# A decoder layer without a setup phase: weights are split between the first tiles, two bias rows move into the attention loop

## The chip, the cores and the metric

One core of a Trainium2 chip runs the kernel. The metric is the device time of one execution in microseconds (us); the median of three runs stands below, and one further execution was profiled.

## The reference

x has 2 x 1024 rows of 512. Three blocks are added to x in turn, each on the layer norm of what came before:

```python
x = x + attn(ln(x))      # 16 heads of 32, q and k scaled to length 1, a window of +-16, every second row
x = x + xattn(ln(x))     # one head of 512 against 2048 context rows, softmax, no scaling
x = x + ffn(ln(x))       # silu(gate) * up, hidden 1536, integer weights / 127
# attn:  q, k, v = split(x @ qkv_w.T + qkv_b);  out @ out_w.T + out_b
# xattn: q = x @ Wq + bq;  k = ctx @ Wk + bk;  scores = q @ k.T
```

The kernel multiplies `Wq` and `Wk` once (`wp`, the merged query weights), so that no keys are projected; `bq` and `bk` then enter as a column `bqp`, a row `wqb_row` and one number `bqbk`. The bias of the values goes through the output weights into `ob_row`.

## The kernel before

The rows are taken apart by even and odd, as the window asks, into four sequences `s` of 512 rows, each of four tiles of 128. The 16 heads stand in four groups `g`, in two pairs `p`. A matrix product in the wanted precision takes three matmuls: every operand is split into a high part, which ACT (ScalarE) copies into the matmul type, and a low part, which DVE (VectorE) subtracts (`three`, line 166).

`attention_phase` (line 204) has two blocks, each with a program per engine, and a barrier between them. The first block (lines 278 to 391) is the setup. SP issues all loads: `wq`, `wk`, four small loads of bias columns, `wo`, the 3 MB of `wqkv`, two bias rows, then three tiles of x. ACT and DVE split the four weights into high and low parts. PE (TensorE) computes, in this order, the row `wqb` (line 373, eight plain matmuls on `wide`, the bias columns broadcast to 128), the product `wp` (48 matmuls), the number `bqbk` (line 383), the column `bqp` (line 387, 32 matmuls of one column) and the row `ob` (line 391). DVE copies the results out.

The second block starts with sequence 0: `spread1` (statistics, DVE), `root1` (POOL), `norm1` (ACT) and `transposes` (PE) for each tile of x; `turned` splits the transposed tile; `project_qk` and `project_v` follow, four tiles each. `qk_tile` (line 801, DVE) adds the bias, `squares` (line 631, ACT) and `square_sums` (line 807, DVE) lead to the lengths, a chain of thirteen small steps on DVE (`lengths`, lines 816 to 838, ending with `rnrm`), `scale_units` (POOL) applies them, and `heads` (line 1005) transposes the scaled heads for the first `scores` (line 1022).

Then each sequence runs 16 slots `n`, four per group: scores of the next slot, `exp` (ACT), `mask` (POOL, line 531), `weighted` (PE, lines 1036 and 1040). The projections of the second pair fill slots 0 to 7, those of the next sequence the slots from 4 on; in slot 4 stand the lengths of the second pair, in slots 5 and 6 its scaling on POOL, in slots 6 and 7 its head transposes, in slots 5 to 8 the scaling of the first group's output. From sequence 1 on, the output projection, the second norm and the merged query of the sequence before are added. The cross attention and the feed-forward follow.

All order is by hand: each engine runs its list from top to bottom. Small matmul results go through a ring of four banks (`work`); `ring_uses` (line 67) lists every use in order, and a use waits until the one four places before is read (`take`). The lengths also take a bank there, four places ahead of the fourth value tile.

Of the kernel before, what the change touches and what calls it, by code (L numbers as in the profile page):

```python
# [20 lines left out]
P = 128  # L21
NB = 2
T = 2048
D = 512
# [42 lines left out]
def ring_uses():  # L67
# [136 lines left out]
def attention_phase(nc, ctx, plan, sem, score, ident, mhalf, wait_pad, q_const, work, ring, links,  # L204
# [11 lines left out]
    over = Plan(nc, plan.at)  # L216
    qk = sb("qk", [P, 2, ST, 2 * P])
    v = sb("v", [P, HG, ST, P])
    qbd_h = sb("qbd_h", [P, 2, 2, SEQ], F32R)
# [4 lines left out]
    sq = sb("sq", [P, PC])  # L224
    rsum = sb("rsum", [P, SEQ])
    o_sc = sb("o_sc", [P, SEQ])
    wo_h = sb("wo_h", [P, DK, D], F32R)
# [11 lines left out]
    over_xn = Plan(nc, plan.at)  # L239
    xn = sb("xn", [P, 2, D])  # L240
    xs = sb("xs", [P, ST, D])
# [20 lines left out]
    raw = over.put("w_raw", [P, DK, 2 * PW])  # L262
    raw_o = over.put("wo_raw", [P, DK, D])
    raw_q = over.put("wq_raw", [P, DK, D])
    raw_k = over.put("wk_raw", [P, DK, D])
    q_h = over_ot.put("wq_h", [P, DK, D], F32R)
    q_l = over_ot.put("wq_l", [P, DK, D], F32R)
    cols = over.put("cols", [P, 3, DK])
    wide = over_xn.put("wide", [P, 2, DK, P])
    k_h = over_x2t.put("wk_h", [P, DK, D], F32R)  # L270
    k_l = over_x2t.put("wk_l", [P, DK, D], F32R)
    w_landed = [sem(f"w_landed{i}") for i in range(5)]
    rows_landed = sem("rows_landed")
    set_hi = sem("set_hi")
    set_lo = sem("set_lo")
    wide_ready = sem("wide_ready")
    consts = sem("consts")
    bias_ready = sem("bias_ready")
    bias_read = sem("bias_read")
# [4 lines left out]
    with nc.Block() as block:  # L284
        @block.sync
        def _(sp):
            sp.dma_start(raw_q[:], wq_t.rearrange("(k p) n -> p k n", p=P)).then_inc(w_landed[0], 16)
            sp.dma_start(raw_k[:], wk_t.rearrange("(k p) n -> p k n", p=P)).then_inc(w_landed[1], 16)
            sp.dma_start(cols[:, 0, :], bq.rearrange("(k p) -> p k", p=P),
                         allow_slow_non_contiguous=True).then_inc(w_landed[4], 16)  # L290
            sp.dma_start(cols[:, 1, :], bk.rearrange("(k p) -> p k", p=P),
                         allow_slow_non_contiguous=True).then_inc(w_landed[4], 16)

            for r in range(2):
                sp.dma_start(cols[:, 2, 2 * r:2 * r + 2], qkv_b_v[r, PC:PW].rearrange("(g p) -> p g", p=P),
                             allow_slow_non_contiguous=True).then_inc(w_landed[4], 16)
            sp.dma_start(raw_o[:], wo_t.rearrange("(k p) n -> p k n", p=P)).then_inc(w_landed[2], 16)
            sp.dma_start(raw[:], wqkv_t.rearrange("(k p) n -> p k n", p=P)).then_inc(w_landed[3], 16)
            sp.dma_start(qkb_row[:], qkv_b_v[:, 0:PC].partition_broadcast(P)).then_inc(rows_landed, 16)
            sp.dma_start(ob_row[:], out_b.partition_broadcast(P)).then_inc(rows_landed, 16)  # L300
            for t in range(3):
                sp.dma_start(x_in[:, t, :], x_v[0][:, t, :]).then_inc(xin_landed[t], 16)
            sp.wait_ge(rows_landed, 32)

        @block.gpsimd
        def _(pool):
            nc.gpsimd.memset(ident[:], 0.0).then_inc(consts, 1)
            nc.gpsimd.memset(band[:], 1.0).then_inc(consts, 1)
            nc.gpsimd.memset(mhalf[:], -0.5).then_inc(consts, 1)
            nc.gpsimd.memset(ones[:], 1.0).then_inc(consts, 1)  # L310
            nc.gpsimd.memset(hmask[:], 0.0).then_inc(consts, 1)
            pool.wait_ge(consts, 5)
            for h in range(HPG):
                nc.gpsimd.memset(hmask[DH * h:DH * h + DH, h % 2:h % 2 + 1], 1.0).then_inc(consts, 1)
            pool.wait_ge(consts, 5 + HPG)
            nc.gpsimd.affine_select(out=ident[:], in_=ident[:], compare_op=ALU.not_equal, fill=1.0,
                                    base=0, pattern=[[-1, P]], channel_multiplier=1).then_inc(consts, 1)

            nc.gpsimd.affine_select(out=band[:], in_=band[:], compare_op=ALU.is_ge, fill=0.0,
                                    base=0, pattern=[[1, WIN]], channel_multiplier=-1).then_inc(consts, 1)  # L320
            pool.wait_ge(consts, 7 + HPG)
            nc.gpsimd.affine_select(out=band[:], in_=band[:], compare_op=ALU.is_ge, fill=0.0,
                                    base=2 * HALO, pattern=[[-1, WIN]], channel_multiplier=1)\
                .then_inc(consts, 1)

        sets = ((raw_q, q_h, q_l, 0), (raw_k, k_h, k_l, 1), (raw_o, wo_h, wo_l, 2),
                (raw, wqkv_h, wqkv_l, 3))

        @block.scalar
        def _(act):  # L330
            for src, hi, lo, n in sets[:2]:
                act.wait_ge(w_landed[n], 16)
                nc.scalar.copy(hi[:], src[:]).then_inc(set_hi, 1)
            act.wait_ge(w_landed[2], 16)
            nc.scalar.copy(wo_h[:], raw_o[:]).then_inc(set_hi, 1)
            act.wait_ge(w_landed[3], 16)
            for k in range(DK):
                nc.scalar.copy(wqkv_h[:, k].rearrange("p g n -> p (g n)"), raw[:, k, :]).then_inc(set_hi, 1)
            for m in range(DK):
                act.wait_ge(prod_ready, m + 1)  # L340
                nc.scalar.copy(wp_h[:, m, :], score[:, m, :]).then_inc(prod_hi, 1)

        @block.vector
        def _(dve):
            dve.wait_ge(w_landed[4], 64)
            nc.vector.tensor_copy(wide[:], cols[:, 1:3, :].unsqueeze(3).to_broadcast([P, 2, DK, P]))\
                .then_inc(wide_ready, 1)
            for n, (src, hi, lo, _) in enumerate(sets[:3]):
                dve.wait_ge(set_hi, n + 1)
                nc.vector.tensor_tensor(lo[:], src[:], hi[:].bitcast(F32), ALU.subtract).then_inc(set_lo, 1)  # L350
            for k in range(DK):
                dve.wait_ge(set_hi, 4 + k)
                nc.vector.tensor_tensor(wqkv_l[:, k].rearrange("p g n -> p (g n)"), raw[:, k, :],
                                        wqkv_h[:, k].rearrange("p g n -> p (g n)").bitcast(F32),
                                        ALU.subtract).then_inc(set_lo, 1)
            for m in range(DK):
                dve.wait_ge(prod_hi, m + 1)
                nc.vector.tensor_tensor(wp_l[:, m, :], score[:, m, :], wp_h[:, m, :].bitcast(F32),
                                        ALU.subtract).then_inc(prod_lo, 1)
            dve.wait_ge(bias_ready, 1)  # L360
            dve.wait_ge(rows_landed, 32)
            nc.vector.tensor_copy(wqb_row[:], work[:, 0, :]).then_inc(bias_read, 1)
            nc.vector.tensor_copy(bqp[:], work[:, 1, 0:DK]).then_inc(bias_read, 1)
            nc.vector.tensor_copy(bqbk[:], work[:, 2, 0:1]).then_inc(bias_read, 1)
            nc.vector.tensor_tensor(ob_row[:], work[:, 3, :], ob_row[:], ALU.add).then_inc(bias_read, 1)

        @block.tensor
        def _(pe):
            pe.wait_ge(wide_ready, 1)
            pe.wait_ge(w_landed[0], 16)  # L370
            pe.wait_ge(w_landed[1], 16)
            for e in range(DK):
                nc.tensor.matmul(work[:, 0, :], wide[:, 0, e, :], raw_q[:, e, :],
                                 start=e == 0, stop=e == DK - 1)
            pe.wait_ge(set_lo, 2)
            for m in range(DK):
                for e in range(DK):
                    last = three(nc.tensor, score[:, m, :], q_h[:, e, P * m:P * m + P],
                                 q_l[:, e, P * m:P * m + P], k_h[:, e, :], k_l[:, e, :],
                                 e == 0, e == DK - 1)  # L380
                last.then_inc(prod_ready, 1)
            for e in range(DK):
                nc.tensor.matmul(work[:, 2, 0:1], wide[:, 0, e, :], cols[:, 0, e:e + 1],
                                 start=e == 0, stop=e == DK - 1)
# [68 lines left out]
    with nc.Block() as block:  # L453
        @block.sync
        def _(sp):
# [15 lines left out]
            for k in range(3, ST + 3):  # L471
                next_tile(k)
# [27 lines left out]
        def _(pool):  # L500
# [51 lines left out]
            for t in range(ST):  # L552
                root1(0, t)
# [1453 lines left out]
```

## Time and profile before

| | before |
|---|---|
| median of three runs, us | 1288.94 (1286.3 to 1292.53) |
| profiled execution, us | 1290.29 |
| its span, first to last instruction, us | 1288.6 |
| PE busy, us | 1231.7 |
| DVE, ACT, POOL busy, us | 550.4, 417.4, 235.2 |
| mean granted PE clock | 0.985 |

PE's clock has two levels, 1.2 and 2.4 GHz; the granted clock is told as a share of the higher. PE's busy times overlap, since a matmul starts before the one before is out; the distance between two starts tells the pace. The profiled execution took 1.35 us more than the median.

### The profile page before, as it was taken

Reading aid. Unit: us, or ns where it says so; the run is one execution under the profiler, and the core shown is the slowest. Engines: PE = TensorE matmul, PEld = TensorE weight load, DVE = VectorE, ACT = ScalarE, POOL = GpSimd, SP = SyncE. Lnnn points to the kernel's source line nnn. Section 1 sums busy time; section 2 is a strip of 40 time slices with the busy share of each in tenths; the row PEclk is TensorE's granted clock in tenths of the full one; section 3 lists DMA queues with packets and bytes.
Section 4 is the critical chain, followed back from the end, with each engine's and each line's share of the span. In section 5 each row is a group of like instructions: output and inputs, shape, how many; then the busy total and the mean of one; then the engine's idle time right before and its main releaser. Section 6 shows DMA issues by size and latency. Waiting matters only on the chain.

```text
span 1288.6 us, 17224 instructions
## 1 busy us (share of the span) xinstructions
PE 1231.7 (96%) x6888; PEld 995.0 (77%) x6888; DVE 550.4 (43%) x1046; ACT 417.4 (32%) x756; POOL 235.2 (18%) x230
## 2 busy tenths in 40 slices
PE   6889999999988999999899999999999999999998
PEld 4567777777766778888788888877888888888887
DVE  5446666685564452323454332335443123123112
ACT  4245454454353342322343222233331112111111
POOL 0146765654653000000000000000000000000000
PEclk9889999999988999999999999999999999999999
DMA  6200020201054251110250111041421001000000
GB/s 245 65 9 26 4 63 1 75 34 59 9 156 156 77 193 33 33 33 25 74 168 28 34 33 33 16 139 58 122 74 66 1 1 35 30 0 18 16 1 33
DMA packets 47813, 73.31 MB, mean 57 GB/s; under 512 B 4225, under 2 KB 16513, under 8 KB 47745
## 3 DMA queue, kind: packets, MB, share of 16 engines
q1 hardware_dynamic: 43392, 63.98, 15.2%
q10 hardware_dynamic: 4352, 8.39, 2.0%
q8 instruction: 47, 0.77, 0.3%
q14 instruction: 22, 0.17, 0.0%
HBM read 55.58 MB, written 16.78 MB: 56 GB/s over the span
## 4 chain that ended last, share of the span: by engine, by line
PE 78%; DVE 6%; issue 5%; POOL 3%; ACT 3%; DMA 1%; ACTq 0%; POOLq 0%; DVEq 0%
PE work L168 13%; PE work L170 12%; PE work L169 12%; PE score L168 11%; PE score L170 10%; PE score L169 10%; PE score L1022 2%; PE work L1568 2%; PE score L1036 1%; DVE rsum L855 1%; PE work L1005 1%; PE score L1040 1%; POOL xs L550 1%; POOL probs L531 1%; PE work L1531 1%
## 5 line engine op out<-in xcount | busy, mean ns | idle before, releaser
L168 PE MATMUL score<-fxt_h,w_hl 128*128 128x512 f32 x384 | 149.6, 390 | 0.8 <-DVE fxt_l L1830 0.8
L170 PE MATMUL score<-fxt_h,w_hl 128*128 128x512 f32 x384 | 149.4, 389 | 0.0
L169 PE MATMUL score<-fxt_l,w_hl 128*128 128x512 f32 x384 | 149.4, 389 | 0.0
L1850 DVE SCALAR_TENSOR_TENSOR hid<-score,gate 128x512 f32<-128x512 f32 x48 | 33.2, 692 | 236.6 <-ACT gate L1779 236.6
L1462 DVE TENSOR_TENSOR pt_l<-work,pt_h 128x512 fp32r<-128x512 f32 x64 | 44.0, 691 | 198.3 <-ACT pt_h L1363 198.3
L1779 ACT ACTIVATE gate<-score 128x512 f32<-128x512 f32 x48 | 28.7, 598 | 265.9 <-PE score L170 265.8
L168 PE MATMUL score<-ct_h,x_q_h 128*128 128x512 f32 x256 | 104.1, 407 | 3.4 <-DVE x_q_l L1411 3.1
L531 POOL TENSOR_TENSOR probs<-probs,band 128x544 f32<-128x544 f32 (+1 forms) x64 | 89.4, 1398 | 77.3 <-ACT probs L652 77.2
L168 PE MATMUL work<-cn_h,pt_h 128*128 128x512 f32 x256 | 102.7, 401 | 0.0
L170 PE MATMUL score<-ct_h,x_q_l 128*128 128x512 f32 x256 | 100.8, 394 | 0.0
L169 PE MATMUL score<-ct_l,x_q_h 128*128 128x512 f32 x256 | 100.2, 391 | 0.0
L170 PE MATMUL work<-cn_h,pt_l 128*128 128x512 f32 x256 | 100.0, 391 | 0.0
L169 PE MATMUL work<-cn_l,pt_h 128*128 128x512 f32 x256 | 99.8, 390 | 0.0
L168 PE MATMUL work<-wqkv_h,xt_h 128*128 128x512 f32 (+1 forms) x256 | 93.9, 367 | 2.0 <-DVE rnrm L838 1.9
L1312 POOL TENSOR_TENSOR xr<-xr,bv_row 128x512 f32<-128x512 f32 x16 | 21.3, 1331 | 405.4 <-DMA xr<-x_scratch 405.4
L1363 ACT CAST pt_h<-work 128x512 fp32r<-128x512 f32 x64 | 37.4, 587 | 177.7 <-PE work L1568 177.7
L169 PE MATMUL work<-wqkv_l,xt_h 128*128 128x512 f32 (+1 forms) x256 | 87.5, 342 | 0.0
L170 PE MATMUL work<-wqkv_h,xt_l 128*128 128x512 f32 (+1 forms) x256 | 87.4, 342 | 0.0
L168 PEld LDWEIGHTS score<-fxt_h,w_hl 128*128 128x128 f32 x384 | 72.1, 188 | 16.1 <-issue 1.2
L170 PEld LDWEIGHTS score<-fxt_h,w_hl 128*128 128x128 f32 x384 | 72.1, 188 | 15.1
L169 PEld LDWEIGHTS score<-fxt_l,w_hl 128*128 128x128 f32 x384 | 72.1, 188 | 14.8
L168 PE MATMUL work<-w_hl,hid_h 128*128 128x512 f32 x192 | 75.5, 393 | 0.9 <-DVE xr L1453 0.8
(182 smaller groups left out, 2497.4 us busy)
## 6 DMA issues: line engine op xcount, KB each, us to landing
x_stage<-in_ctx_n SPq DMA_DIRECT2D x16, 512.0 KB, 5.2
x_stage<-in_ctx_n ACTq DMA_DIRECT2D x16, 512.0 KB, 3.7
x_in<-in_x SPq DMA_DIRECT2D x16, 256.0 KB, 2.7
xs<-in_x SPq DMA_DIRECT2D x4, 1024.0 KB, 5.2
x_scratch<-xs SPq DMA_DIRECT2D x4, 1024.0 KB, 4.6
qp_scratch<-xs SPq DMA_DIRECT2D x4, 1024.0 KB, 4.5
x_q_raw<-qp_scratch SPq DMA_DIRECT2D x16, 256.0 KB, 2.8
xr<-x_scratch SPq DMA_DIRECT2D x16, 256.0 KB, 2.7
```

The costliest lines, as they stand in the source:

```text
L168: pe.matmul(out, hi_s, hi_m, start=first, stop=False)
L169: pe.matmul(out, hi_s, lo_m, start=False, stop=False)
L170: return pe.matmul(out, lo_s, hi_m, start=False, stop=last)
L531: PL.tensor_tensor(probs[:, n % 2, :, 0:w], probs[:, n % 2, :, 0:w], band[:, c0:c0 + w].unsqueeze(1).to_broadcast([P, HPG, w]), ALU.mult). ...
L550: PL.tensor_tensor(xs[:, t, :], xs[:, t, :], ob_row[:], ALU.add).then_inc(xb_done, 1)
L1022: last = PE.matmul(out[a], kt[r, g % 2, c], qt[r, g % 2, :, lo:lo + w], start=first_mm, stop=last_mm)
L1312: nc.gpsimd.tensor_tensor(xr[:, par, :], xr[:, par, :], bv_row[:], ALU.add).then_inc(xb_done, 1)
L1363: nc.scalar.copy(pt_h[:, 4 * c:4 * c + 4, :], work[:, c % 2, :].rearrange("p (k q) -> p k q", q=P)).then_inc(pth_done, 1)
L1462: V.tensor_tensor(pt_l[:, 4 * c:4 * c + 4, :], work[:, c % 2, :].rearrange("p (k q) -> p k q", q=P), pt_h[:, 4 * c:4 * c + 4, :].bitcast(F ...
L1568: last = PE.transpose(work[:, c % 2, P * k:P * k + P], pr[:, 512 * c + P * k:512 * c + P * k + P], ident[:])
L1779: nc.scalar.activation(gate[:, f % 2, :], score[:, 2 * (f % 2), :], ACT.Silu, scale=WSCALE)\
L1850: V.scalar_tensor_tensor(hid[:], score[:, 2 * (f % 2) + 1, :], WSCALE, gate[:, f % 2, :], ALU.mult, ALU.mult).then_inc(hid_done, 1)
```

## The change

The first block goes. Its work is placed in the second, by hand:

- SP loads three tiles of x first, then the weights of pair 0 in four pieces, the bias row of queries and keys, the weights of pair 1 in four pieces, the fourth tile of x (it waits for the first norm), then `wq`, `wk`, the columns, `wo`, the output bias. The load of `xs` waits for the low part of `wo`.
- ACT splits parts 0 to 7 (`wqkv`), then `wq` and `wk`, between the first norms, turns and squares (`part_hi`); DVE has the low parts (`part_lo`) between the same steps. `wide` is now split too, in slot 2, and `wo` in slot 5, both of sequence 0.
- PE waits for the first four low parts ahead of the first projection. The product and the bias columns stand behind the fourth value tile and ahead of the first head transposes. The two rows are computed in slots 4 and 8 of sequence 0, in banks of the ring, now with three matmuls per step.
- Buffers are placed so that raw weights lie where nothing is in use yet.

```diff
+    yield ("bq",)
     yield from (("kt", 0, 0), ("qt", 0, 0), ("kt", 0, 1), ("qt", 0, 1))
...
+            if not s and n in (4, 8):
+                yield ("wqb",) if n == 4 else ("ob",)
...
# SP
+            for t in range(3):
+                sp.dma_start(x_in[:, t, :], x_v[0][:, t, :]).then_inc(xin_landed[t], 16)
+            for k in range(DK):
+                sp.dma_start(raw[:, 0, k, :], wqkv_v[:, 0, k, :]).then_inc(wqkv_landed[0][k], 16)
+            sp.dma_start(qkb_row[:], qkv_b_v[:, 0:PC].partition_broadcast(P)).then_inc(qkb_landed, 16)
+            for k in range(DK):
+                sp.dma_start(raw[:, 1, k, :], wqkv_v[:, 1, k, :]).then_inc(wqkv_landed[1][k], 16)
+            next_tile(3)
...
+                if not s:
+                    sp.wait_ge(set_lo, WO + 1)
+                    sp.dma_start(xs[:], x_v[0]).then_inc(xs_landed, 16)
# ACT
             norm1(0, 0)
             norm1(0, 1)
+            part_hi(0)
+            part_hi(1)
             turned("x", 0, 0, xt_h, x_hi)
+            part_hi(2)
+            part_hi(3)
             norm1(0, 2)
             turned("x", 0, 1, xt_h, x_hi)
             norm1(0, 3)
+            part_hi(4)
+            part_hi(5)
             squares(0, 0, 0)
             turned("x", 0, 2, xt_h, x_hi)
+            part_hi(6)
+            part_hi(7)
             squares(0, 0, 1)
             turned("x", 0, 3, xt_h, x_hi)
+            part_hi(WQ)
             squares(0, 0, 2)
+            part_hi(WK)
             squares(0, 0, 3)
...
+                    if not s and n in (2, 5):
+                        part_hi(WIDE if n == 2 else WO)
# DVE
+            part_lo(0)
+            part_lo(1)
+            turned("x", 0, 0, xt_h, xt_l, x_hi)
+            part_lo(2)
+            part_lo(3)
             spread1(0, 2)
+            turned("x", 0, 1, xt_h, xt_l, x_hi)
             spread1(0, 3)
+            part_lo(4)
+            part_lo(5)
+            dve.wait_ge(qkb_landed, 16)
             qk_tile(0, 0, 0)
             turned("x", 0, 2, xt_h, xt_l, x_hi)
             square_sums(0, 0, 0)
+            part_lo(6)
+            part_lo(7)
             qk_tile(0, 0, 1)
             turned("x", 0, 3, xt_h, xt_l, x_hi)
             square_sums(0, 0, 1)
+            dve.wait_ge(cols_landed, 64)
+            V.tensor_copy(wide[:], cols[:, 1:3, :].unsqueeze(3).to_broadcast([P, 2, DK, P])).then_inc(wide_ready, 1)
+            part_lo(WQ)
             qk_tile(0, 0, 2)
             square_sums(0, 0, 2)
+            part_lo(WK)
             qk_tile(0, 0, 3)
             square_sums(0, 0, 3)
             lengths(0, 0)
...
+                    if not s and n == 2:
+                        part_lo(WIDE)
+                    if not s and n == 4:
+                        wait_filled(dve, ("wqb",))
+                        V.tensor_copy(wqb_row[:], bank(("wqb",))).then_inc(dve_freed, 1)
+                    if not s and n == 5:
+                        part_lo(WO)
# PE
             for t in range(ST):
                 project_v(0, 0, t)
+            pe.wait_ge(set_lo, WK + 1)
+            for m in range(DK):
+                for e in range(DK):
+                    last = three(PE, score[:, m, :], q_h[:, e, P * m:P * m + P], q_l[:, e, P * m:P * m + P],
+                                 k_h[:, e, :], k_l[:, e, :], e == 0, e == DK - 1)
+                last.then_inc(prod_ready, 1)
+            bias_columns()
             heads(0, 0)
             heads(0, 1)
...
+                    if not s and n == 4:
+                        pe.wait_ge(set_lo, WIDE + 1)
+                        bias_row(("wqb",), 0, q_h, q_l)
+                    if not s and n == 8:
+                        pe.wait_ge(set_lo, WO + 1)
+                        bias_row(("ob",), 1, wo_h, wo_l)
```

## Rows read from the trace of the kernel before

**Rows 1.** The page, busy time of the engines: us, share of the span, instructions

```profile
PE 1231.7 (96%) x6888; PEld 995.0 (77%) x6888; DVE 550.4 (43%) x1046; ACT 417.4 (32%) x756; POOL 235.2 (18%) x230
```

**Rows 2.** Timeline, setup: start us, duration us, engine, line, operation, out<-in

```profile
0.81 0.44 SPq L287 DMA_DIRECT2D wq_raw<-in_wq_t  x1
...
10.57 0.70 DVE L346 COPY wide<-cols 128x1024 f32<-128x1024 f32 x1 [10.57 <-DMA cols<-in_qkv_b]
...
11.32 5.82 PE L373 MATMUL work<-wq_raw,wide 128*128 128x512 f32 x8 [11.32 <-DVE wide L346]
...
27.91 0.95 PE L383 MATMUL work<-cols,wide 128*128 128x1 f32 x8
...
28.72 3.71 PE L387 MATMUL work<-cols,wk_raw 128*128 128x1 f32 x32
...
32.29 5.38 PE L391 MATMUL work<-wo_raw,wide 128*128 128x512 f32 x8
```

**Rows 3.** Groups of instructions of the setup: total us, mean ns | idle before

```profile
L353 DVE TENSOR_TENSOR wqkv_l<-w_raw,wqkv_h 128x1536 fp32r<-128x1536 f32 x4 | 6.8, 1752 | 4.0 <-ACT wqkv_h L338 4.0
...
L338 ACT CAST wqkv_h<-w_raw 128x1536 fp32r<-128x1536 f32 x4 | 5.6, 1477 | 5.7 <-DMA w_raw<-in_wqkv_t 5.7
...
L350 DVE TENSOR_TENSOR wk_l<-wk_raw,wk_h 128x2048 fp32r<-128x2048 f32 x1 | 2.3, 2285 | 0.0
...
L333 ACT CAST wk_h<-wk_raw 128x2048 fp32r<-128x2048 f32 x1 | 1.9, 1901 | 1.2 <-DMA wk_raw<-in_wk_t 1.2
```

**Rows 4.** The chain of waits, 39 to 73 us: start us, duration us, what

```profile
39.54 0.64 DVE stats L774
...
42.66 0.68 ACT xn L603
43.38 0.57 ACT xt_h L624
...
59.23 0.70 DVE qk L801
59.95 0.64 ACT sq L631
...
61.42 0.24 DVE work L816
...
64.81 0.57 DVE rnrm L838
...
67.42 1.98 PE work L1005 x8
...
72.19 0.66 PE score L1022 x6
```

**Rows 5.** Who waited for whom, 39 to 75 us: us in total, times, longest

```profile
PE work L168 <- DVE rnrm L838: 1.9, 1, 1.9
```

**Rows 6.** Stretches: length, busy us by engine, granted clock, DMA share, GB/s

```profile
22.00:23.00 1.00, 1.00 (x6) 0.82 (x5) 1.00 (x1) 1.00 (x1) 0.00 (x0) 1.00 1.05 385
33.00:34.00 1.00, 1.00 (x3) 0.48 (x2) 0.00 (x0) 0.00 (x0) 0.00 (x0) 0.50 0.00 0
46.00:48.00 2.00, 2.00 (x6) 1.52 (x6) 0.92 (x4) 0.61 (x1) 0.82 (x2) 0.50 0.38 141
50.00:60.00 10.00, 10.00 (x54) 8.46 (x53) 6.02 (x9) 2.89 (x6) 0.00 (x0) 1.00 0.03 11
```

**Rows 7.** DMA issues: operation, count, KB each, us from issue to landing

```profile
x_in<-in_x SPq DMA_DIRECT2D x16, 256.0 KB, 2.7
...
wq_raw<-in_wq_t SPq DMA_DIRECT2D x1, 1024.0 KB, 5.6
```

**Rows 8.** Timeline of PE, slots 6 and 8 of the first sequence

```profile
100.41 1.09 PE L1005 MATMUL work<-ident,qk 128*128 128x128 f32 x8 [0.98 <-POOL qk L525]
...
112.22 0.44 PE L1036 MATMUL score<-probs,v 128*32 128x136 f32 x8 [0.44 <-ACT o_sc L661]
```

**Rows 9.** Timeline of DVE, slot 6 of the first sequence

```profile
102.17 0.63 DVE L844 TENSOR_TENSOR kt_l<-work,kt_h 128x512 fp32r<-128x512 f32 x1
```

More of the change, by code:

```diff
@@ L215, in attention_phase @@
     qkb_row = sb("qkb_row", [P, 2, PC])
-    over = Plan(nc, plan.at)
     qk = sb("qk", [P, 2, ST, 2 * P])
     v = sb("v", [P, HG, ST, P])
+    over = Plan(nc, plan.at)
     qbd_h = sb("qbd_h", [P, 2, 2, SEQ], F32R)
@@ L283, in attention_phase @@
     qkv_b_v = qkv_b.rearrange("(r n) -> r n", r=2)
[L284 to L384, printed above, removed]
-            for m in range(DK):
-                for e in range(DK):
-                    nc.tensor.matmul(work[:, 1, m:m + 1], raw_k[:, e, P * m:P * m + P],
-                                     cols[:, 0, e:e + 1], start=e == 0, stop=e == DK - 1)
-            pe.wait_ge(w_landed[2], 16)
-            for e in range(DK):
-                last = nc.tensor.matmul(work[:, 3, :], wide[:, 1, e, :], raw_o[:, e, :],
-                                        start=e == 0, stop=e == DK - 1)
-            last.then_inc(bias_ready, 1)
@@ L395, in attention_phase @@
+    wqkv_v = wqkv_t.rearrange("(k p) (g n) -> p g k n", p=P, g=2)
+    parts = [(raw[:, p, k, :], wqkv_h[:, k, p, :], wqkv_l[:, k, p, :], wqkv_landed[p][k], 16)
+             for p in range(2) for k in range(DK)]
+    parts += [(raw_q[:], q_h[:], q_l[:], w_landed[0], 16), (raw_k[:], k_h[:], k_l[:], w_landed[1], 16),
+              (wide[:], wide_h[:], wide_l[:], wide_ready, 1), (raw_o[:], wo_h[:], wo_l[:], w_landed[2], 16)]
+    WQ, WK, WIDE, WO = 2 * DK, 2 * DK + 1, 2 * DK + 2, 2 * DK + 3
     scb, o_bank, r_bank = score[:, 0:2, :], score[:, 2, :], score[:, 3, :]
@@ L501, in _, with constants @@
             PL = nc.gpsimd
+            def constants(pool):
+                PL.memset(mhalf[:], -0.5).then_inc(consts, 1)
+                PL.memset(ident[:], 0.0).then_inc(consts, 1)
+                PL.memset(band[:], 1.0).then_inc(consts, 1)
+                PL.memset(ones[:], 1.0).then_inc(consts, 1)
+                PL.memset(hmask[:], 0.0).then_inc(consts, 1)
+                pool.wait_ge(consts, 5)
+                for h in range(HPG):
+                    PL.memset(hmask[DH * h:DH * h + DH, h % 2:h % 2 + 1], 1.0).then_inc(consts, 1)
+                pool.wait_ge(consts, 5 + HPG)
+                PL.affine_select(out=ident[:], in_=ident[:], compare_op=ALU.not_equal, fill=1.0,
+                                 base=0, pattern=[[-1, P]], channel_multiplier=1).then_inc(consts, 1)
+                PL.affine_select(out=band[:], in_=band[:], compare_op=ALU.is_ge, fill=0.0,
+                                 base=0, pattern=[[1, WIN]], channel_multiplier=-1).then_inc(consts, 1)
+                pool.wait_ge(consts, 7 + HPG)
+                PL.affine_select(out=band[:], in_=band[:], compare_op=ALU.is_ge, fill=0.0,
+                                 base=2 * HALO, pattern=[[-1, WIN]], channel_multiplier=1).then_inc(consts, 1)
+                pool.wait_ge(consts, CONSTS)
             def root1(s, t):
@@ L596, in _, with part_hi @@
             A = nc.scalar
+            def part_hi(n):
+                src, hi, _, landed, count = parts[n]
+                act.wait_ge(landed, count)
+                A.copy(hi, src).then_inc(set_hi, 1)
             def norm1(s, t):
@@ L689, in _ @@
                 v_tile(0, 0, t)
+            for m in range(DK):
+                act.wait_ge(prod_ready, m + 1)
+                A.copy(wp_h[:, m, :], score[:, m, :]).then_inc(prod_hi, 1)
+            act.wait_ge(consts, CONSTS)
             heads_hi(0, 0)
@@ L892, in _ @@
             lengths(0, 0)
+            for m in range(DK):
+                dve.wait_ge(prod_hi, m + 1)
+                V.tensor_tensor(wp_l[:, m, :], score[:, m, :], wp_h[:, m, :].bitcast(F32),
+                                ALU.subtract).then_inc(prod_lo, 1)
+            wait_filled(dve, ("bq",))
+            V.tensor_copy(bqp[:], bank(("bq",))[:, 0:DK]).then_inc(bq_done, 1)
+            V.tensor_copy(bqbk[:], bank(("bq",))[:, DK:DK + 1]).then_inc(dve_freed, 1)
+            dve.wait_ge(consts, CONSTS)
             heads_lo(0, 0)
@@ L1006, in heads, with bias_columns, bias_row @@
                     last.then_inc(filled, 1)
+            def bias_columns():
+                out = take(("bq",))
+                pe.wait_ge(wide_ready, 1)
+                for m in range(DK):
+                    for e in range(DK):
+                        PE.matmul(out[:, m:m + 1], raw_k[:, e, P * m:P * m + P], cols[:, 0, e:e + 1],
+                                  start=e == 0, stop=e == DK - 1)
+                for e in range(DK):
+                    last = PE.matmul(out[:, DK:DK + 1], wide[:, 0, e, :], cols[:, 0, e:e + 1],
+                                     start=e == 0, stop=e == DK - 1)
+                last.then_inc(filled, 1)
+            def bias_row(key, n, w_h, w_l):
+                out = take(key)
+                for e in range(DK):
+                    last = three(PE, out, wide_h[:, n, e, :], wide_l[:, n, e, :], w_h[:, e, :], w_l[:, e, :],
+                                 e == 0, e == DK - 1)
+                last.then_inc(filled, 1)
             def scores(s, n):
```

61 lines of the change are left out of this document (46 added, 15 removed).

## The prediction

> **What bounds the kernel now.** I read the page first: TensorE (PE) is busy for 96% of the span [rows 1], so the time is PE's work plus the stretches in which PE waits, and an edit counts only by how far it moves PE's work. Then the timeline of the first 43 us: PE does nothing until the broadcast `wide` is there, works from 11.32 us on setup (the `wqb` row, the product, the bias columns, the `ob` row) and is through at 37.67 [rows 2]. The chain of waits then shows the layer norm of the first tile at 39.54, the last query/key tile at 59.23, the Newton lengths from 61.42 to 65.38, the head transposes at 67.42 and the first scores at 72.19 [rows 4]. The wait table names the one stop inside: the fourth value tile waits 1.9 us for `rnrm`, the end of the lengths [rows 5]. From 72.19 on the order of work is that of the attention loop, and before and after differ there only in slots 2, 4, 5 and 8 of the first sequence. So two numbers decide: when the first head transposes start (now 67.42), and what the additions to those slots cost.
>
> **Part 1: the setup, worked as a chain.** In the new order DVE and ACT do, between the steps of the first query/key tiles, the splitting of all weights that they now do before the barrier.
> - Landing. The first load now is issued at 0.81 [rows 2]. A 256 KB piece of x lands 2.7 us after issue, a first load of 1 MB 5.6 [rows 7]; I take 3.2, near the row of equal size, so x0 lands at 4.0. Later bytes follow at 385 GB/s, the rate of a stretch with small loads back to back [rows 6]: a piece of the weights (128 x 768 x 4 bytes, 0.39 MB) takes 1.0 us. x2 lands at 5.4, the fourth weight piece at 9.5, the eighth at 15, the fourth x tile (SP issues it once the first norm is done, behind the pieces) at 15.7, `wq` at 18.4, `wk` at 21.1. The four column loads and `wo` come behind these and are first used at 31 and in slot 5.
> - From the statistics of one tile to two normalized tiles is 3.8 us (39.54 to 43.34) [rows 4]; with the hand-over 4.0, and I take 3.0 for one alone, a pass over the second tile less. The second norm is done at 8.0.
> - A half piece costs ACT 0.74 and DVE 0.88, half of the 128 x 1536 rows [rows 3]; an ACT turn copy 0.57 and a DVE pass over 128 x 512 0.70 [rows 4]. ACT does two pieces, a turn, two pieces: 8.0 + 4 x 0.74 + 0.57 = 11.5. DVE trails and has the fourth low part at 12.75; PE starts the first projection there; before, not even the first statistics had begun until 39.54. The weight pieces (9.5) and x are not what it waits for.
> - Then DVE and ACT alternate, with one step ready at a time: norm of tile 2, 3.0 (15.75); turn of tile 1, 0.57 + 0.70 (17.0); norm of tile 3, 3.0 (20.0); pieces 4 and 5, 2 x 0.74 + 0.88 (22.4); query/key tile 0 and its square, 0.70 + 0.67 (23.8); turn of tile 2, 1.27 (25.1); a square sum and low parts 6 and 7, 2.4 (27.5); tile 1 and its square, 1.37 (28.9); turn of tile 3, 1.27 (30.2); a square sum, the copy of `wide` (0.70 [rows 2]) and the low part of `wq` (2.29 [rows 3]), 3.6 (33.8); tile 2 and its square, 1.3 (35.1); `wk` high on ACT (1.90) and low on DVE (2.29), 4.2 (39.3); tile 3, its square and sum, 2.05 (41.35); lengths, 4.05 (45.4). PE's projections (12 matmuls at the product's pace, below: 2.75 us each at full clock, about twice that at half) lie beside this with room.
> - PE now meets the lengths at 45.4, with only its first three value tiles done: the bank of the fourth was the lengths' bank before and still is [rows 5], and **the product and the bias columns stand behind that tile in PE's order**. So after 45.4 come, in series: the value tile 1.4; the product 10.95 (48 matmuls; before, 17.14 to 27.91 with a slow start [rows 2]); the columns 4.5 (27.91 to 32.43 [rows 2]). That is 62.3 at full clock. POOL's scaling of the units, the `wp` splits and the two small bias copies are hidden beside the product and columns; without that cover POOL's scaling alone would be the about 2 us between 65.38 and 67.42 [rows 4].
> - Clock. The third value tile waits for the bank of query/key tile 3 (40.0) and the fourth for the lengths (45.4), so PE will have waited some 4 us twice just ahead. After the wait before 42.5 the granted clock still stood at 0.50 in 46 to 48 us, and it was 1.00 from 50 [rows 6]; I take 4.6 us at half, so 2.3 lost. Bounds: nothing, or all of the product (rival 3). So the heads start at **64.7, 2.7 us earlier** than 67.42. They should be as slow as before (1.98 for eight [rows 4]): behind the one-column matmuls the clock fell in before too, to 0.50 at 33 [rows 6]. The step to the first scores, 4.8 us, stays.
> - Bounds of this part: with the overlap of neighbouring DVE instructions, full clock and x at 3.5, 6 us earlier; with x at 5.6 and a wait of 0.5 at each hand-over of the chain not hidden, 2 us later.
>
> So of the 39 us ahead of the first norm nearly all comes back: the chain of DVE and ACT is lengthened by the splits (8 x 0.88 + 2 x 2.29 + 0.70 = 12.3 on DVE, and ACT's waits), and 17 us of PE work (value tile, product and columns) are in series behind it.
>
> **Part 2: the rows in slots 4 and 8.** The old rows were 5.82 and 5.38 us of PE [rows 2]. The new ones take 12 matmuls each at the product's pace, 2.75 us, together 5.5. Is there room? Before, PE waited in this stretch 0.98 at the second pair's head transposes for POOL [rows 8], and 0.44 at the first attention of slot 8 [rows 8].
> - Slot 4: the row sits ahead of the slot's attention, so that and the next scores come 2.75 later; their exponent and mask follow, POOL's scaling stands behind the mask, and the head transposes start 1.8 later than 100.41. About 0.95 is hidden.
> - Slot 5: ACT splits `wo` (1.90) ahead of a norm, an exponential and the key copy; DVE (2.29) ahead of the low parts of the keys, and also has the `wqb` copy (0.70, as other passes over 128 x 512) [rows 3, 4]. The key part that started at 102.17 [rows 9] starts at about 106.3, and the last value tile, which takes that bank, waits for it: PE is 3.1 late at the end of slot 7. DVE's second inverse is late by 4, so the output scaling on POOL, its low part and the bank copies on ACT, for which slot 8 waits [rows 8], come 3.4 late.
> - Slot 8: the `ob` row fills that wait first: PE arrives at 117.2 where it was at 112.22, **5.0 later**. Behind it PE is bound again, and nothing gives it back.
> - Bounds: 3.5 if both waits hide fully and DVE's delay nothing; 6.5 if slot 8's wait adds as well.
> - `wide`'s split in slot 2 (about 1.0 on ACT, 1.15 on DVE, from half of the 2048-wide rows [rows 3]) goes into waits for PE's projections; unhidden it is 2. SP's new wait for the low part of `wo` holds the load of xs and, behind it, the next tiles' loads; these are needed a sequence later. Constants on POOL stand ahead of the first root and are, as before, the first work of that engine, while x is still on its way. Each costs nothing.
>
> **The sum.** -2.7 + 5.0 = +2.3 us. Against the profiled execution (1290.29, span 1288.6) that is 1292.6; this execution lies 1.35 above the median of 1288.94, so the forecast is **1291.2**, which counts as no change (0.5%, 6.4 us, is about what a measurement of this kernel can tell). Its own range is -2.5 to +8.5: 1286.4 to 1297.4.
>
> **The rivals.**
> 1. The clock and the slots are kinder: no slow stretch at the product (-2.3), heads at full clock (1.09 as at 100.41 [rows 8] for 1.98, -0.9), half of the slots' cost hidden (-2.5): 1285.5. For it: the clock was 1.00 from 50 to 60, where PE worked without a break [rows 6]. Against it: two breaks of 4 us just ahead. Chance 0.15.
> 2. The splits fit into gaps of the chain. Before, the chain from the first norm to the lengths' end took 25.9 us [rows 4]; if the 12.3 us of DVE were mostly hidden, the lengths would end near 33, twelve earlier: -2.7 - 12 + 5 = 1279. Against it: the order is fixed by hand and puts the parts ahead of the step that the chain needs. Chance 0.15.
> 3. **Slower:** the product runs at half clock throughout, because PE's pauses ahead of it leave it there: 10.95 lost instead of 2.3, 1299.9. It decides if the clock at the product's middle (some 6 us in) is still 0.50. For it: 0.50 in 46 to 48 [rows 6], four us into work. Against: the old product ran at full clock after one row of 5.82 us [rows 2]. Chance 0.10.
> 4. The pieces are paid one by one, 2.7 us each as for one x tile [rows 7] and 3.0 for a weight piece: the fourth weight piece lands at 21.4 instead of 9.5, ten after its need, and the fourth x tile at 39, another 12 late: 1313. Against: 385 GB/s at a full DMA share with small loads in line [rows 6]. Chance 0.03. The Trainium skill, DMA: Bandwidth & Descriptors, sections Anatomy of one DMA and Bandwidth, speaks for this one and against the change: it gives each DMA a fixed part of about 2.0 us and asks for transfers of 1 MiB or more; paid in series that would be 1313's direction, and the trace agrees only for a lone load.
>
> **How the numbers follow.** The forecast has 0.57, the rivals 0.15, 0.15, 0.10 and 0.03. Range 1281 to 1298: it leaves out about half of rival 2, most of rival 3 and rival 4. Faster by over 0.5% (below 1282.5): rival 2 and a little of rival 1, 0.16. Slower (above 1295.4): rivals 3 and 4 and the upper end of the forecast, 0.17. Same: 0.67.
>
> **What would show it.** PE's first projection at about 13 us; the end of the lengths at about 45; PE idle some 4 us before the second-last and before the last value tile; the product from 47 to 60 with its first part at half clock; the head transposes at about 65; in slot 5 DVE's `wo` pass right ahead of the key part, and slot 8's attention about 2 us later than 112.2. The prediction is wrong if the lengths end before 40, or if slot 8's attention comes less than 42 us after the first scores (45 forecast; 40.0 before, 72.19 [rows 4] to 112.22 [rows 8]).

## The result and the profile after

| | before | after |
|---|---|---|
| median, us (seven runs each, side by side) | 1288.6 (1286.3 to 1292.53) | 1294.17 (1291.41 to 1296.04) |
| ratio to before, 95% interval | | 1.004 (1.0024 to 1.0056) |
| profiled execution, us | 1290.29 | 1291.41 |
| its span, us | 1288.6 | 1289.7 |
| mean granted PE clock | 0.985 | 0.983 |

The change makes the kernel 0.4% slower, 5.6 us by the medians: within the half per cent called no change (6.4 us), but with an interval that does not hold 1 and reaches to 0.56%. The forecast was +2.3 us. PE's busy time is what it was [rows 1]:

```profile
PE 1231.3 (95%) x6896; PEld 1000.2 (78%) x6896; DVE 556.0 (43%) x1051; ACT 418.2 (32%) x761; POOL 237.2 (18%) x230
```

A matmul at half clock is busy for longer (in the product, a start every 0.43 us instead of 0.23), so this sum does not tell more work from a slower clock. The chain of waits of after from 0 to 75 us (start us, duration us, what) answers to [rows 4]; `work` L171 at 44.48 is the last value tile, `score` L171 the product, L1023 and L1026 the bias columns, L1014 the head transposes, L1052 the first scores:

```profile
3.70 0.08 DVE stats L746
...
36.10 2.29 DVE wk_l L773
...
40.49 0.24 DVE work L793
...
43.87 0.57 DVE rnrm L815
44.44 0.04 issue
44.48 0.58 PE work L171
...
47.41 0.43 PE score L171
...
59.74 3.46 PE work L1023 x32
63.20 0.97 PE work L1026 x8
64.17 1.82 PE work L1014 x8
...
68.87 0.65 PE score L1052 x6
```

The statistics begin 36 us earlier than before (3.70 against 39.54), the head transposes only 3.3 us (64.17 against 67.42), and so do the first scores (68.87 against 72.19). Who made PE wait up to 125 us (us in total, times, longest), as [rows 5]:

```profile
PE work L990 <- ACT xn L559: 6.9, 1, 6.9
PE work L171 <- DVE xt_l L767: 4.1, 1, 4.1
PE work L171 <- DVE wqkv_l L773: 3.8, 1, 3.8
PE work L171 <- DVE rnrm L815: 3.2, 1, 3.2
PE work L171 <- DVE qk L778: 3.2, 1, 3.2
PE work L171 <- DVE kt_l L821: 2.2, 1, 2.2
```

The first five lie in the setup chain; the sixth is in slot 7 and was not there before. No load is in that list. Three stretches of after (columns as in [rows 6]; the clock is the number behind POOL's). The first holds the last value tile and the start of the product, the second most of the product, the third the wait and the work behind it in slot 7:

```profile
44.00:50.00 6.00, 5.52 (x19) 4.94 (x20) 0.43 (x1) 0.37 (x1) 3.79 (x2) 0.50 0.00 0
...
52.00:60.00 8.00, 8.00 (x40) 6.66 (x38) 2.08 (x3) 1.58 (x4) 0.00 (x0) 1.00 0.00 0
...
104.00:108.00 4.00, 3.02 (x14) 3.02 (x15) 4.00 (x6) 0.05 (x1) 2.10 (x1) 0.61 0.74 232
```

In slots 5 to 8 the timelines show the rest. PE, which answers to [rows 8] (in brackets its idle time just before, and who ended it):

```profile
75.32 0.44 PE L1066 MATMUL score<-probs,v 128*32 128x136 f32 x8
...
99.15 1.09 PE L1014 MATMUL work<-ident,qk 128*128 128x128 f32 x8 [0.86 <-POOL qk L475]
...
104.98 0.58 PE L171 MATMUL work<-wqkv_h,xt_h 128*128 128x256 f32 x1 [2.24 <-DVE kt_l L821]
...
110.11 0.44 PE L1066 MATMUL score<-probs,v 128*32 128x136 f32 x8
...
114.18 0.39 PE L171 MATMUL work<-wo_h,wide_h 128*128 128x512 f32 x1
...
116.99 0.44 PE L1066 MATMUL score<-probs,v 128*32 128x136 f32 x8
```

and DVE, which answers to [rows 9]:

```profile
101.04 3.29 DVE L773 TENSOR_TENSOR wo_l<-wo_raw,wo_h 128x2048 fp32r<-128x2048 f32 x1
104.25 0.68 DVE L821 TENSOR_TENSOR kt_l<-work,kt_h 128x512 fp32r<-128x512 f32 x1
```

and POOL:

```profile
100.82 1.36 POOL L481 TENSOR_TENSOR probs<-probs,band 128x544 f32<-128x544 f32 x1 [0.37 <-ACT probs L608]
102.14 3.97 POOL L475 TENSOR_TENSOR qk<-qk,rnrm 128x1024 f32<-128x1024 f32 x1
```

Slot 8's attention starts at 116.99 instead of 112.22: 48.1 us after the first scores, where 40.0 was before and 45 forecast. So after is 3.3 ahead at the first scores and 4.8 behind at slot 8: the slots cost 8.1.

Since the clock of the first slot differs between executions, the experiments are compared by another distance as well: from slot 0's attention to slot 8's (both 128x136 matmuls of `probs,v`). Before it is 33.6 (78.62 to 112.22 [rows 8]), in after 41.7 (75.32 to 116.99), 8.1 more again. PE before, the attention of slots 0 and 7:

```profile
78.62 0.44 PE L1036 MATMUL score<-probs,v 128*32 128x136 f32 x8
...
107.59 0.44 PE L1036 MATMUL score<-probs,v 128*32 128x136 f32 x8
```

### The profile page after: what moved, and what is told of

It is laid out like the page before. It is cut to its first block, busy times and chain, and to the rows that moved or that the text cites. A ratio compares the mean times of both kernels' runs of the same rounds, so it can differ in the third digit from the quotient of the medians.

```text
span 1289.7 us, 17252 instructions
## 1 busy us (share of the span) xinstructions
PE 1231.3 (95%) x6896; PEld 1000.2 (78%) x6896; DVE 556.0 (43%) x1051; ACT 418.2 (32%) x761; POOL 237.2 (18%) x230
## 4 chain that ended last, share of the span: by engine, by line
PE 80%; DVE 8%; issue 5%; ACT 3%; POOL 3%; DMA 1%; ACTq 0%; DVEq 0%; POOLq 0%
PE work L171 13%; PE work L173 12%; PE work L172 12%; PE score L171 11%; PE score L173 11%; PE score L172 11%; PE score L1052 2%; PE work L1614 2%; PE score L1066 1%; DVE rsum L832 1%; PE score L1070 1%; PE work L1014 1%; PE work L990 1%; PE work L1577 1%; POOL xs L500 1%
## 5 line engine op out<-in xcount | busy, mean ns | idle before, releaser
L171 PE MATMUL score<-fxt_h,w_hl 128*128 128x512 f32 x384 | 149.6, 390 | 0.8 <-DVE fxt_l L1876 0.8
L171 PE MATMUL work<-wqkv_h,xt_h 128*128 128x512 f32 (+1 forms) x256 | 96.3, 376 | 16.6 <-DVE xt_l L767 4.1
L171 PE MATMUL score<-ct_h,x_q_h 128*128 128x512 f32 x256 | 103.9, 406 | 3.9 <-DVE x_q_l L1457 3.6
L171 PE MATMUL work<-cn_h,pt_h 128*128 128x512 f32 x256 | 102.7, 401 | 0.0
L171 PEld LDWEIGHTS score<-fxt_h,w_hl 128*128 128x128 f32 x384 | 72.1, 188 | 16.0 <-issue 1.2
L171 PE MATMUL work<-w_hl,hid_h 128*128 128x512 f32 x192 | 75.5, 393 | 0.9 <-DVE xr L1499 0.8
```

The source lines that it names most:

```text
L171: pe.matmul(out, hi_s, hi_m, start=first, stop=False)
```

## The experiments

The theory, called A in the expectations: after's time is the two terms of the sum, a setup chain in series with the product, and slots in which the `wo` split and the rows delay PE. The rival, B in each, says that the edit in question gives (nearly) nothing. Each kernel is after with the edit shown. The measured times in one table (before ran beside them: 1288.75 for the first four, 1288.27 for the last three; starts in us from each kernel's own PE timeline). Each timeline is of one execution, and not always a typical one: that of rows_cut took 1282.51, 6.7 under its median, that of wo_early 1293.89, 4.0 above its own.

| kernel | median, us | ratio to before, 95% | first scores | slot 0's attention | slot 8's | distance |
|---|---|---|---|---|---|---|
| before | 1288.6 | | 72.19 | 78.62 | 112.22 | 33.6 |
| after | 1294.17 | 1.004 (1.0024 to 1.0056) | 68.87 | 75.32 | 116.99 | 41.7 |
| wo_early | 1289.87 | 1.0003 (0.9992 to 1.0014) | 69.27 | 75.76 | 113.66 | 37.9 |
| prod_first | 1288.6 | 1.0002 (0.999 to 1.0014) | 63.56 | 68.43 | 108.63 | 40.2 |
| rows_cut | 1289.22 | 1.0007 (0.9995 to 1.0018) | 68.37 | 73.24 | 111.87 | 38.6 |
| early_and_first | 1283.97 | 0.9959 (0.9943 to 0.9976) | 62.80 | 70.43 | 108.29 | 37.9 |
| late_only | 1288.41 | 1.0002 (0.9991 to 1.0014) | 63.48 | 69.97 | 111.66 | 41.7 |
| late_pair1 | 1279.23 | 0.9923 (0.9908 to 0.9938) | 57.64 | 65.28 | 103.18 | 37.9 |
| fill_gaps | 1275.14 | 0.9891 (0.9866 to 0.9916) | 59.73 | 64.64 | 98.22 | 33.6 |

**wo_early: the splits of `wide` and `wo` in slots 0 and 1.**

```diff
-                    if not s and n in (2, 5):
-                        part_hi(WIDE if n == 2 else WO)
+                    if not s and n in (0, 1):
+                        part_hi(WIDE if n == 0 else WO)
```

(and the low parts on DVE likewise)

> The splits of wide and wo stand in slots 0 and 1 of the first sequence instead of 2 and 5; the two bias rows stay in slots 4 and 8. Theory A (in slot 5 DVE's pass over wo, 3.29 us long, holds the key part; PE waits 2.2 us for it, its clock falls and it loses 1.3 more): the pass takes 2.3 us, since POOL has only a mask beside it there, PE no longer waits for the key part, and from the first scores to slot 8's attention it takes about 44.4 us instead of 48.2 (40.0 before the change); the time is about 1290.4, 3.8 below the changed kernel's 1294.2. Theory B (the added PE work of the two rows is the whole cost, the split hides): still 48 us and 1294.

Measured: 1289.87, and slot 8's attention 44.4 us after the first scores (113.66 - 69.27). DVE, then POOL:

```profile
83.21 2.29 DVE L773 TENSOR_TENSOR wo_l<-wo_raw,wo_h 128x2048 fp32r<-128x2048 f32 x1 [0.88 <-ACT wo_h L552]
...
101.51 0.63 DVE L821 TENSOR_TENSOR kt_l<-work,kt_h 128x512 fp32r<-128x512 f32 x1
```

```profile
83.78 2.95 POOL L481 TENSOR_TENSOR probs<-probs,band 128x544 f32<-128x544 f32 x1 [3.08 <-ACT probs L608]
...
102.21 1.91 POOL L475 TENSOR_TENSOR qk<-qk,rnrm 128x1024 f32<-128x1024 f32 x1
```

The key part starts 2.7 us earlier than in after, PE no longer waits for it there, and the distance falls by 3.8. That is what the place of the `wo` split costs (the move of `wide` shows nothing: from slot 0's attention to slot 3's it is 12.4 us here and in after). The expectation gave as its reason that POOL has only a mask beside the pass; in after it was a mask, too, that held the pass up. What differs is which of the two starts first: here the pass (83.21, the mask 83.78), in after the mask (100.82, the pass 101.04). What is left above before's 33.6, 4.3, belongs to the rest of part 2.

**prod_first: the product ahead of the third value tile**, so that PE does it while it would wait for the lengths.

```diff
-            for t in range(ST):
-                project_v(0, 0, t)
+            project_v(0, 0, 0)
+            project_v(0, 0, 1)
             pe.wait_ge(set_lo, WK + 1)
...
+            project_v(0, 0, 2)
+            project_v(0, 0, 3)
             bias_columns()
```

> The product stands ahead of the third value tile instead of behind the fourth; nothing else is moved. Theory A (PE idles through the lengths while the product stands in line behind a tile that waits for them): the product starts when the low part of wk is there, at about 38.4 us instead of 47.4, the head transposes at about 57.8 instead of 64.2, and the time is about 1287.8, 6.4 below 1294.2. Theory B (the way to the first scores is set by the splits and the lengths alone): head transposes at 62 or later, the time within 2 us of 1294.2.

Measured: 1288.6; first scores 5.3 earlier than in after. PE's waits up to 300 us:

```profile
PE score L171 <- DVE wk_l L773: 2.9, 1, 2.9
```

The product now starts when the low part of `wk` is there, at 39.4 instead of 47.4, and the wait for `rnrm` is gone from the list. So the order on PE (product behind the tile that waits for the lengths) was a cost by itself, of 5.

**rows_cut: each of the two rows as one matmul instead of twelve.** It leaves eleven of each row's twelve matmuls out, so the rows hold a part of their sums.

```diff
-                for e in range(DK):
-                    last = three(PE, out, wide_h[:, n, e, :], wide_l[:, n, e, :], w_h[:, e, :], w_l[:, e, :],
-                                 e == 0, e == DK - 1)
+                last = PE.matmul(out, wide_h[:, n, 0, :], w_h[:, 0, :], start=True, stop=True)
```

> Each of the two bias rows is one matmul instead of twelve, so that the rows' values are incomplete; all waits, splits and copies stay. Theory A (the rows are PE work on the path, and the pass over wo adds its own wait): 5.0 us of PE work go, about 4.2 of them on the path, slot 8's attention comes about 44 us after the first scores instead of 48.2, the time is about 1290. Theory B (the DVE pass in slot 5 alone sets the slots' length, the rows hide beside it): 47 us or more and 1293 to 1294.

Measured: 1289.22, and the distance falls by 3.0 (41.7 to 38.6). PE's timeline, slots 4 to 8:

```profile
92.19 0.38 PE L171 MATMUL work<-wqkv_h,xt_h 128*128 128x256 f32 x1 [1.74 <-DVE rnrm L815]
...
102.20 0.58 PE L171 MATMUL work<-wqkv_h,xt_h 128*128 128x256 f32 x1 [3.15 <-DVE kt_l L821]
...
111.87 0.44 PE L1064 MATMUL score<-probs,v 128*32 128x136 f32 x8 [0.20 <-ACT o_sc L617]
```

The work taken out is 22 matmuls of 0.23, 5.1 us; 3.0 of it shows in the distance (from the first scores, where 44 was forecast, it is 43.5), for PE reaches the second pair's lengths and the key part earlier and waits longer: 1.74 that was not there, and 3.15 instead of 2.24. So the `wqb` row was partly cover for DVE's delay, and the two causes overlap: undoing the one gives 3.8, the other 3.0, and the sum, 6.8, is not the 8.1.

**early_and_first: wo_early and prod_first together**, to see whether they are two terms or one.

```diff
+                    if not s and n in (0, 1):
+                        part_hi(WIDE if n == 0 else WO)
...
+            project_v(0, 0, 0)
+            project_v(0, 0, 1)
             pe.wait_ge(set_lo, WK + 1)
```

> Both moves: splits of wide and wo in slots 0 and 1, the product ahead of the third value tile. Theory A (two separate causes, one in the setup and one in the slots): the gains add up, about 10.2 us, 1284.0, below the kernel before by 4 to 5. Theory B (one gain is eaten by the other's wait): no better than the better of the two alone, 1288 or more.

Measured: 1283.97. By the ratios wo_early gives 4.8 (0.0037 of 1288.75), prod_first 4.9 and both 10.4: within the intervals they add, as two terms in series must.

**late_only: the splits of the second pair's weights behind the lengths.** A wait of ACT ahead of its `kt_h` copies and one of PE in slot 0 make sure that they are done.

```diff
-            part_hi(4)
-            part_hi(5)
...
-            part_hi(6)
-            part_hi(7)
...
             squares(0, 0, 3)
+            for k in range(DK):
+                part_hi(PAIR1 + k)
...
             lengths(0, 0)
+            for k in range(DK):
+                part_lo(PAIR1 + k)
```

> Against the changed kernel one move: the splits of the second pair's weights (four high parts on ACT, four low parts on DVE) go from between the first tiles to behind the lengths; the product stays behind the fourth value tile. Theory A (the chain of DVE and ACT sets the end of the lengths, and every split in it counts): four DVE parts of 0.88 and the two waits for ACT's high parts of 0.8 and more leave the chain, the lengths end at about 38.5 us instead of 44.4, the head transposes start at about 58.3 instead of 64.2, the time is about 1288.3, 5.9 below 1294.2. Theory B (PE's projections would be late next, and the clock slow): the lengths end at 42 or later, the gain is under 2 us.

Measured: 1288.41. DVE and PE:

```profile
38.46 0.56 DVE L814 RECIPROCAL rnrm<-work 128x64 f32<-128x64 f32 x1
```

```profile
63.48 0.39 PE L1049 MATMUL score<-qbd_h,kt_h 64*128 64x272 f32 x2 [1.19 <-DVE qbd_l L824]
```

The lengths end 5.4 us earlier (39.0 against 44.4), the first scores as much (63.48 against 68.87), and the distance stays at 41.7. So the splits were paid one after the other on the chain, as the prediction had it.

**late_pair1: wo_early, prod_first and late_only together.** The edits are the three diffs above.

```diff
+            for k in range(DK):
+                part_hi(PAIR1 + k)
...
+                    if not s and n in (0, 1):
+                        part_hi(WIDE if n == 0 else WO)
...
+            project_v(0, 0, 0)
+            project_v(0, 0, 1)
             pe.wait_ge(set_lo, WK + 1)
```

> Three moves together: splits of wide and wo in slots 0 and 1, the product ahead of the third value tile, the splits of the second pair behind the lengths. Theory A (three separate causes, whose gains add): the product starts at about 33 us, when the low part of wk is there, the head transposes at about 52.5 instead of 58.7 with two moves, and the time is about 1277.8, 6 below the 1284.0 of the two and 11 below the kernel before. Theory B (PE reaches its own end of work and the third move gives nothing more): 1283 to 1284.

Measured: 1279.23, 14.9 under after. The first scores come 11.2 earlier (5.3 and 5.4 in the kernels with one of the edits) and the distance is 3.8 less, as in wo_early. Between them the first slot is 1.2 longer (57.64 to 65.28, against 68.87 to 75.32), at a lower clock (0.53 in 58 to 65, against 0.72 in 69 to 75 of after). So the three terms add, less some clock.

**fill_gaps: late_pair1, and the rows in places where PE has room.** The `wqb` row goes ahead of the first scores, the `ob` row into slot 13, the `wide` split behind the product.

```diff
             heads(0, 1)
+            pe.wait_ge(set_lo, WIDE + 1)
+            bias_row(("wqb",), 0, q_h, q_l)
             pe.wait_ge(prod_lo, DK)
...
-                    if not s and n == 4:
-                        pe.wait_ge(set_lo, WIDE + 1)
-                        bias_row(("wqb",), 0, q_h, q_l)
-                    if not s and n == 8:
+                    if not s and n == 13:
                         pe.wait_ge(set_lo, WO + 1)
                         bias_row(("ob",), 1, wo_h, wo_l)
```

> As with the three moves, and the two bias rows leave slots 4 and 8: the row wqb stands behind the second head transposes, where PE waits some 2.6 us for the low parts of the first scores, and the row ob in slot 13, where PE waits for POOL. wide is split behind the product. Theory A (what the rows cost is what no wait covers): of 5.5 us of PE work about 2.6 is hidden at the first scores and 1 in slot 13, against about 1.4 in slots 4 and 8, and PE's clock does not fall ahead of the first scores (about 2 more); the time is about 1273.5, 4 below that of the three moves. Theory B (PE's work counts wherever it stands): within 1.5 us of the three moves.

Measured: 1275.14, 1.1% under before (ratio 0.9891) and the fastest of all. PE, first scores and slot 8's attention:

```profile
59.73 0.39 PE L1050 MATMUL score<-qbd_h,kt_h 64*128 64x272 f32 x2
...
98.22 0.44 PE L1064 MATMUL score<-probs,v 128*32 128x136 f32 x8 [0.44 <-ACT o_sc L618]
```

The first scores follow the row without the wait for `qbd_l` that all the others have there: the row fills it (2.1 later than in late_pair1 for 2.75 of work). The distance is 33.6, as before the change, and even the 0.44 of [rows 8] is back. Up to slot 8 all 8.1 us are gone, and the first scores are 12.5 earlier than before. What the rows still cost stands elsewhere: the 2.1 ahead of the first scores, and 0.8 behind slot 8, where the `ob` row now is (28.3 from slot 8's attention to slot 15's, 27.5 before and in after). The first slot takes 4.9 instead of late_pair1's 7.6, at a clock of 1.00 in 60 to 65 us. That the row keeps the clock up there is not shown: rows_cut, which does the same work as after up to that place, has 4.9 too where after has 6.5.

## Why the prediction was right, and which term was mis-sized

The call, no change within half a per cent, held, and so did the range (1281 to 1298); 1294.17 is 3.0 above the forecast. The mechanism held in part 1 and in most of part 2; one term was too small. That the call held all the same is in part luck: 5.6 us were measured where 6.4 would have been a change, and part 1 gained 0.6 more than forecast against the 3.1 that part 2 missed.

**Part 1 held step by step.** Start of the first projection: 12.75 forecast, 12.65 measured. In between, the query/key tile 0 with its square was forecast to be done at 23.8 and the low part of `wk` at 39.3; on the chain they are at 23.6 and 38.4. End of the lengths: 45.4 and 44.4; DVE's neighbouring passes overlap a little, which the sum left out. Value tile and product at half clock at first: from 44.48 to 47.41 the tile took 2.93 instead of the forecast 1.4, the product 12.33 (47.41 to 59.74) instead of 10.95, together 2.9 more where 2.3 was taken; the columns 4.43 (4.5 forecast). Heads at 64.17 for 64.7, the step to the first scores 4.70 for 4.8. Sum -3.3 for -2.7. The two breaks of PE ahead of it, forecast at some 4 us each, are 3.2 and 3.2. The terms that the prediction put at nothing show none: from slot 0's attention to slot 3's, with the split of `wide`, it is 12.4 in both kernels, and from slot 8's to slot 15's, behind the held load of `xs`, 27.5 in both. prod_first and late_only take this chain apart and find both links at their price: 5.3 for the order on PE, 5.4 for the second pair's splits.

**Part 2 was mis-sized: 8.1 instead of 5.0, past its bound of 6.5.** Against before shifted by the first scores' -3.3, the steps are:
- Slot 4: the head transposes of slot 6 start 2.1 late (99.15 against 100.41 - 3.3) for 1.8 forecast: 0.7 of the row is hidden where 0.95 was taken.
- Slot 5: this step failed. The key part comes 5.4 late (104.25 against 102.17 - 3.3) for 4.1 forecast. Of the 1.3 more, 0.3 came down from slot 4; 1.0 is the `wo` pass, which took 3.29 us and not the 2.29 of the `wk` row from which it was priced. POOL's mask started just before it, and the pass got through only after the mask. The scaling on POOL behind it took 3.97, where the same instruction takes 1.91 in wo_early. The upper bound had no such term: "slot 8's wait adds" spoke of PE's wait alone. PE starts the last value tile 4.4 late (104.98 against 103.93 - 3.3).
- Then PE, which waited 2.24 us there, fell to half clock: the stretch 104 to 108 has 0.61. On the chain of waits, the last value tile took 2.93 instead of before's 1.62 (104.00 to 105.62), and the transposes behind it 0.67 instead of 0.44: 1.5 us that the sum did not have, though it had the same effect in its setup part. Slot 7's attention is 5.8 late (110.11 against 107.59 - 3.3) for 3.1. This loss is not always there: in prod_first, behind a wait of 2.25 at the same tile, the clock stayed at 1.00, and its distance is 1.5 less than after's; in late_only, behind a wait of 2.25 too, it fell again.
- Slot 8: the `ob` row adds 2.25 (6.88 from slot 7's attention to slot 8's, 4.63 before) for 1.9.

The lines of the third step, first the chain of waits in after, then in before:

```profile
104.98 0.58 PE work L171
...
107.91 0.67 PE work L990 x4
```

```profile
104.00 0.31 PE work L168
...
105.62 0.44 PE work L981 x4
```

and the stretches behind the same tile in prod_first, then in late_only (columns as in [rows 6]):

```profile
97.00:101.00 4.00, 2.89 (x24) 2.57 (x25) 4.00 (x6) 1.09 (x3) 2.23 (x1) 1.00 0.65 223
```

```profile
99.00:103.00 4.00, 3.37 (x16) 3.10 (x16) 4.00 (x5) 0.37 (x1) 1.75 (x1) 0.62 0.86 281
```

Of the missing 3.1, then, 2.7 arise by slot 7's attention (1.3 more in the key part, 1.5 in the clock) and 0.35 in slot 8. That the place of the split was the cause, wo_early shows: 3.8 of the 8.1 go when only the splits move.

**The rivals.** Rival 2 (the splits fit into gaps) would have put the end of the lengths near 33; it is 44.4, and late_only shows that the moved splits bring their time back. Rival 3 (the product at half clock throughout) asked for 0.50 in the product's middle: 1.00 in 52 to 60. Rival 4 (pieces paid one by one): the eight weight pieces, queued together, land 7.6 us after issue by the median, and no engine's wait is put down to one of them. The first four land at 7.36, 8.34, 9.29 and 10.26, 1.0 us apart as forecast. The figures of the Trainium skill that the prediction set beside this rival are given there (DMA: Bandwidth & Descriptors, sections Anatomy of one DMA and Bandwidth) for loads that GpSimd issues. Here SP issues them, and at 1.0 us apart they do not pay a fixed part one after the other. Issues of after (operation, count, KB each, us to landing):

```profile
w_raw<-in_wqkv_t SPq DMA_DIRECT2D x8, 384.0 KB, 7.6
```

Rival 1 (kinder clock and slots) asked for no slow stretch at the product, eight head transposes in 1.09 and half of the slots' cost; measured were 2.9 more, 1.82, and more than the whole.

**What stays open.** The two profiled executions differ by only 1.1 us, the medians by 5.6. At slot 8 after is 4.8 behind and stays so to about 355 us; from 475 us it is 2.45, from 640 on 1.4. Single executions of one kernel spread over 4.6 us (after: 1291.41 to 1296.04, the profiled one the lowest) to 9.7 (fill_gaps), and no run here takes those later stretches apart. The medians of the experiments mostly follow the first 120 us: fill_gaps is 18.8 earlier than after at slot 8's attention and 19.0 faster, and five more agree within 1.5. prod_first does not: it is 8.4 earlier there and 5.6 faster, and its profiled execution lies 3.6 under its median.

## What to carry to other kernels

Work that leaves a setup block is not hidden by being placed between the steps of a chain: from the first statistics to the end of the lengths it now takes 40.7 us instead of 25.8, and from there to the head transposes, with the product in line, 19.7 instead of 2.0. That gave back all but 3.3 of the 36 us by which the first norm moved forward. Place each moved step where the trace shows its engine waiting and nothing on the bounding engine queued behind it: the product ahead of the wait for the lengths, splits behind the last step that the chain needs, a row into the wait for the first scores; the same work then gained 1.1%. And when a pass is moved next to other engines' passes, price it with what runs beside it, not from a row where it ran alone.

## What the runs showed of the hardware

A DVE pass with both operands in SBUF and a POOL pass shut each other out, whichever starts second standing until the first is done. In after the `wo` pass starts at 101.04 while the mask runs to 102.18; 102.18 + 2.29 = 104.47, and it ends at 104.33. The scaling starts at 102.14, behind the pass: 104.33 + 1.92 = 106.25, and it ends at 106.11. In wo_early the order is turned: the pass (83.21, done at 85.50) came first and takes 2.29, and the mask, 1.36 elsewhere, ends at 86.73 against 85.50 + 1.36 = 86.86. Each time the second takes the other's remainder plus its own time, less 0.13 or 0.14. In wo_early nothing waits for that mask, so it cost nothing there. No kernel was made for this alone; the same pairs stand in the others (the mask first and 3.27 to 3.29 for the pass in prod_first, late_only and rows_cut; the pass first and 2.29 in early_and_first, late_pair1 and fill_gaps). The key part, whose one operand is a matmul bank, takes 0.68 beside the scaling, 0.63 to 0.69 elsewhere.

The Trainium skill (SBUF — State Buffer, sections Who interferes with whom and Summary: rules for kernel authors) states this: a DVE instruction with two SBUF inputs contends with a GpSimd instruction that reads SBUF, and the second one to issue fully blocks until the first finishes. The trace agrees, by the three ends above. The prediction did not weigh it.

PE's clock fell behind short waits, and not each time: after 2.24 us of waiting to half (0.61 in 104 to 108 of after), after 2.25 in one kernel too (0.62 in 99 to 103 of late_only) and in another not at all (1.00 in 97 to 101 of prod_first). A wait on PE can thus cost more than its length: here 2.24 us were followed by 1.5 lost.
